# The second convolution of a pre-activation binary block, one step nearer to the first

## The chip, the cores and the metric

The kernel runs on one core of a Trainium2 chip. The metric is device time in microseconds (us), the median of several executions. The core has TensorE (PE in the profile; PEld is its weight load), VectorE (DVE), ScalarE (ACT), GpSimd (POOL) and SyncE (SP), each with its own in-order queue; semaphores order work between them.

## The reference, cut to what matters

```python
def _gn(v, G=32, eps=1e-05):            # group norm: 4 channels x 32 x 32 pixels
    ...
    return ((g - m) / jnp.sqrt(s + eps)).reshape(v.shape)

def _pad(x):                            # one row below, one column at each side
    return jnp.pad(x, ((0, 0), (0, 0), (0, 1), (1, 1)))

def _L0_conv_ref(x, w1, gamma1, ..., w2, gamma2, ...):
    out = _pad(x)
    out = _conv(bsign(out), bsign(w1))              # 2 x 3 taps, 128 -> 128 channels
    out = jax.nn.relu(_bn(out, gamma1, beta1, mean1, var1))
    out = _pad(out)
    out = _conv(bsign(out), bsign(w2))
    out = _bn(out, gamma2, beta2, mean2, var2) + x
    return jax.nn.relu(out)

x = x + _L0_conv_ref(_gn(x), ...)                   # x: (32, 128, 32, 32) float32
```

Both convolutions take signs only, of the activations and of the weights.

## The kernel before, in words

The 128 channels are the partitions, and the work unit is one image of 1024 pixels (all 32 images stay in SBUF, tile `xs`). A loop over steps `t` runs on every engine, written out by hand; in a step each engine works at several images at once, each at another stage.

Stages of image i, with the function that does each:

- Loads (SP) run ahead by themselves. VectorE takes `moments` and `aggregate` of image t + 6; once in four images `fold` (five small instructions, in the steps with t % 4 == 2) makes group sums, and POOL's `scalars` and `bias` make mean, rstd and scales for four images in the steps around.
- First convolution: ScalarE's `sign` writes the signs (tile `planes`). VectorE's `differences(0, i)` makes even minus odd rows (tile `diffs`). TensorE's `shared(0, i)` does three matmuls of 128x128 by 128x512 with summed weights, ScalarE's `seed(0, i)` copies that bank to the second one, and `own(0, i)` does six matmuls on the differences. Every fourth image (and the first four) is *plain*: no seed and no differences, `shared` and `own` are six matmuls each (line 700).
- `threshold(i)` (ScalarE, line 286) turns the first convolution's sums into the signs for the second.
- Second convolution: `differences(1, i)` on VectorE, `shared(1, i)`, `seed(1, i)` and `own(1, i)` as above. For images 25 to 28 VectorE does the seed (`late_seed`, line 423).
- `residual(i)` (VectorE, two instructions, line 414; four half ones, line 406, for the last image) writes scale times sums plus x into `u`; `relu(i)` (ScalarE, line 313 or 309); `add_input(i)` adds `u` to `xs`, for even images with four POOL adds (line 649), for odd ones with one accumulating DMA that POOL issues (line 640). For the last five images POOL adds the first half and VectorE's `finish` (line 437) the second. SP stores each image when it is complete.

In step t, before, the orders are: TensorE `shared(0, t)`, `own(1, t - 3)`, `shared(1, t - 2)`, `own(0, t)`; ScalarE `threshold(t - 1)`, `seed(0, t)`, `sign(t + 1)`, `seed(1, t - 2)`, `relu(t - 4)`; VectorE `differences(1, t - 1)`, the fold where there is one, half the moments, `residual(t - 3)`, the other half, `differences(0, t + 1)`, `aggregate`; POOL its scalars and `add_input(t - 5)`. The first four steps of VectorE are listed apart in `early`.

Waits that matter here: `shared(1, i)` needs `threshold(i)` and, since it writes the bank of image i - 2, `residual(i - 2)`; `own` needs its differences and its seed; `threshold(i)` needs `own(0, i)`; `residual(i)` needs `own(1, i)`, the scales of its batch, and that image i - 4 was added (`u` has four slots); POOL's adds wait until a named `differences(1, ...)` is done. `sum_taps` (three one-column matmuls into a bank of the second convolution) and VectorE's copy of it to `tap_shift` come once; `shared(1, 1)` and POOL's `bias(0)` wait for the copy.

Of the kernel before, what the change touches and what calls it, by code (L numbers as in the profile page):

```python
# [15 lines left out]
BATCH = 4  # L16
# [5 lines left out]
def bass_preact_binary_conv(nc, x, w, prm, out):  # L22
# [12 lines left out]
    B, C, H, W = x.shape  # L35
# [25 lines left out]
    with ExitStack() as ctx:  # L61
# [150 lines left out]

            return 0 <= i < B

        END = B + 4
        @block.sync
        def _(sp):
            def load(j):
# [29 lines left out]
        @block.scalar  # L248
        def _(act):
            act.dma_start(prm_sb[:], prm).then_inc(prm_loaded, 16)  # L250
            act.wait_ge(w_loaded[0], 16)
            nc.scalar.activation(w_sign[:, 0], w_raw[:, 0], ACT.Sign).then_inc(w_signed, 1)
            act.wait_ge(cleared, CLEARS)

            def sign_w2():

                act.wait_ge(w_loaded[1], 16)
                act.wait_ge(sign_ready, 1)
                nc.scalar.activation(w_sign[:, 1], w_raw[:, 1], ACT.Sign, scale=th_sign[:]).then_inc(w_signed, 1)

            def sign(i):

                if not has(i):
                    return
                if i < len(LAST_CHAIN) * BATCH:
                    act.wait_ge(scal_step, chain_scals(chain_of(i)) + 1)
                else:
                    act.wait_ge(scal_step, scals(i // BATCH) + 1)
                if i >= SLOTS[0]:
                    act.wait_ge(conv_done[0], i - SLOTS[0] + 1)  # L270
                nc.scalar.activation(even_odd(planes[0][:, i % BATCH]), by_parity(image(i)), ACT.Sign,  # L271
                                     bias=neg_mean[:, i:i + 1]).then_inc(planes_ready[0], 1)

            def threshold(i):

                if not has(i):
                    return
                q = i % 2
                act.wait_ge(conv_done[0], i + 1)
                if i == 0:  # L280
                    act.wait_ge(threshold_ready, 1)
                    act.wait_ge(pads_ready, 2)
                if i >= 2:
                    act.wait_ge(shared_done[1], i - 1)
                    act.wait_ge(diffs_ready[1], i - 1)
                nc.scalar.activation(even_odd(planes[1][:, q]), acc[0][:, q].rearrange("p e (r c) -> p e r c", c=W),  # L286
                                     ACT.Sign, bias=th_bias[:]).then_inc(planes_ready[1], 1)

            def seed(l, i):

                if not has(i):
                    return
                if plain(l, i):
                    return
                if l == 1 and i in range(*SEEDS):
                    return
                sums = bank(l, i)
                act.wait_ge(shared_done[l], paired(l, i))
                nc.scalar.copy(sums[:, 1, :], sums[:, 0, :]).then_inc(seeded[l], 1)  # L299

            def relu(i):

                if not has(i):
                    return
                act.wait_ge(bias_ready, i // BATCH + 1)
                if i == B - 1:
                    for h in range(HALVES):
                        act.wait_ge(tail_u, h + 1)
                        nc.scalar.activation(u[:, i % BATCH, half(h)], u[:, i % BATCH, half(h)], ACT.Relu, bias=z_bias[:, i:i + 1],
                                             scale=rstd[:, i:i + 1]).then_inc(tail_v, 1)  # L310
                    return
                act.wait_ge(u_ready, i + 1)
                nc.scalar.activation(u[:, i % BATCH, :], u[:, i % BATCH, :], ACT.Relu, bias=z_bias[:, i:i + 1],  # L313
                                     scale=rstd[:, i:i + 1]).then_inc(v_ready, 1)

            for t in range(-1, END):
                threshold(t - 1)
                seed(0, t)
                sign(t + 1)
                if t == 0:  # L320
                    sign_w2()
                seed(1, t - 2)
                relu(t - 4)

        @block.vector
        def _(dve):
# [126 lines left out]
            def early(t):  # L453
# [13 lines left out]
                elif t == 1:  # L467
# [8 lines left out]
                    differences(1, 0)  # L476
                    early_moments(4, 1)
                elif t == 2:
                    early_moments(5)
                    early_aggregate(4)  # L480
                    differences(1, 1)
                    early_aggregate(5)
                    for n in range(FOLD):
                        early_fold(3, n)
                        if n % 2:
                            early_moments(6, n // 2)

                    dve.wait_ge(taps_summed, 1)
                    nc.vector.tensor_copy(tap_shift[:], acc[1][:, 1, 0, 0:1]).then_inc(tap_shift_ready, 1)
                elif t == 3:  # L490
                    differences(1, 2)
                    early_aggregate(6)
                    early_moments(7)
                    residual(0)
                    early_aggregate(7)
                    for n in range(FOLD):
                        early_fold(4, n)
                        if n % 2:
                            early_moments(8, n // 2)

            def step(t):
# [16 lines left out]
                if folding:  # L518
                    fold(3, *chain)
                    fold(4, *chain)  # L520
                if t == B + 2:
                    finish(B - 3)
                residual(t - 3)
                if t - 2 in range(*SEEDS):
                    late_seed(t - 2)
                moments(1, t + AHEAD)
                differences(0, t + 1)
                aggregate(t + AHEAD)
                if B - TAIL <= t - 4 < B - 3:
                    finish(t - 4)  # L530
                if t == B + 3:
                    finish(B - 1)

            for t in range(END):
# [3 lines left out]
        def _(pool):  # L538
# [94 lines left out]
            def add_input(i, h0, h1):  # L633
# [7 lines left out]
                    return  # L641
                if h0 == 0:
                    pool.wait_ge(v_ready, i + 1)
                    pool.wait_ge(diffs_ready[1], min(i + 5, B))
                    if (i + 5) % BATCH == 2 and 2 * BATCH <= i + 7 < B:
                        pool.wait_ge(fold_step, folds((i + 7) // BATCH) + 2)
                for h in range(h0, min(h1, ADDS // HALVES) if i >= B - TAIL else h1):
                    xi = image(i)[:, half(h, ADDS)]
                    nc.gpsimd.tensor_tensor(xi, xi, u[:, i % BATCH, half(h, ADDS)], ALU.add).then_inc(out_ready, 1)  # L649
# [8 lines left out]
            for t in range(END + 1):  # L658
# [8 lines left out]
                elif 2 <= b < NB and t % BATCH == 1:  # L667
                    scalars(b, 6, SCAL)
                    bias(b)
                add_input(t - 5, 0, 2)  # L670
                if 2 <= b < NB and t % BATCH == 2:
                    scalars(b, 0, 1)
                add_input(t - 5, 2, ADDS)

        @block.tensor
        def _(pe):
# [65 lines left out]

            for t in range(END):
                shared(0, t)
                if t >= B:
                    shared(1, t - 2)
                    own(1, t - 3)
                else:
                    own(1, t - 3)
                    shared(1, t - 2)  # L750
                own(0, t)
                if t == 1:
                    sum_taps()


# [23 lines left out]
```

## Time and profile before

| | us |
| --- | --- |
| median of 3 runs | 158.41 (158.38 to 158.76) |
| the profiled execution, as timed | 158.7 |
| its span in the profile | 156.9 |
| TensorE busy | 142.1 (91%) |
| VectorE busy | 142.7 (91%) |
| ScalarE busy | 133.4 (85%) |
| POOL busy | 98.0 (62%) |

The span is the time from the first to the last recorded event of the profiled execution; 1.8 us of its time lie around it. The granted TensorE clock is full in every slice with matmuls. A busy share is an average over stages, so the rows further down are of single stretches. In the timeline a row starts with its start and its length in us, and a merged row has a count (x6); where an instruction stood behind another at its engine, its length includes some overlap.

### The profile page before, as it was taken

The page shows a single profiled execution, that of the slowest core. Times are in us where ns is not written, and L with a number is a line of the kernel's source. Part 1 is how long each engine was busy: PE and PEld are TensorE (multiplying, and loading weights), DVE is VectorE, ACT ScalarE, POOL GpSimd, SP SyncE. Part 2 cuts the span into 40 slices and gives each one's busy share as a digit, 9 for nine tenths or more (in the row PEclk, how much of TensorE's full clock was granted, in tenths as well). Part 3 has the DMA queues.
Part 4 walks back from the last instruction along what each step waited for, and adds up shares of the span by engine and source line. Part 5 has one row for each costly group of instructions (what it writes and reads, how often), then busy time and mean ns, then how long its engine had stood idle before and what let it go on. Part 6 is the DMA issues. An engine that isn't in the chain of part 4 may idle for free.

```text
span 156.9 us, 2339 instructions
## 1 busy us (share of the span) xinstructions
PE 142.1 (91%) x625; PEld 60.2 (38%) x625; DVE 142.7 (91%) x288; ACT 133.4 (85%) x150; POOL 98.0 (62%) x193
## 2 busy tenths in 40 slices
PE   7977799999899979999999999999999999999900
PEld 2223344434344424444444444444444434444300
DVE  2689999999999969999999999999999899997992
ACT  3427866899979999799999999999999999997860
POOL 0654721756489527893489439872889288927890
PEclk9999999999999999999999999999999999999995
DMA  5999999999999999469637855668366934693877
GB/s 151 305 418 414 387 399 411 410 382 394 277 380 417 307 267 367 161 119 334 194 140 134 291 114 243 139 233 187 140 196 186 281 143 150 148 316 57 353 285 298
DMA packets 12396, 41.31 MB, mean 263 GB/s; under 512 B 1504, under 2 KB 1504, under 8 KB 12384
## 3 DMA queue, kind: packets, MB, share of 16 engines
q1 hardware_dynamic: 10368, 34.35, 56.2%
q0 software_dynamic: 1872, 6.82, 22.6%
q8 instruction: 5, 0.08, 0.2%
q14 instruction: 7, 0.06, 0.1%
q10 hardware_dynamic: 144, 0.00, 0.1%
HBM read 17.57 MB, written 16.78 MB: 219 GB/s over the span
## 4 chain that ended last, share of the span: by engine, by line
PE 55%; DVE 19%; DMA 10%; issue 5%; POOL 4%; ACT 3%; SPq 1%; DVEq 1%; POOLq 0%; ACTq 0%
PE acc L739 31%; PE acc L721 16%; PE acc L700 9%; DVE bn L343 6%; DMA xs<-u 6%; DVE u L414 5%; DMA xs<-x 4%; DVE xs L437 2%; DVE diffs L388 2%; POOL xs L649 2%; ACT planes L286 1%; DVE stat L352 1%; DVE u L406 1%; ACT u L313 1%; ACT planes L271 1%
## 5 line engine op out<-in xcount | busy, mean ns | idle before, releaser
L739 PE MATMUL acc<-diffs,w_sign 128*128 128x512 bf16 x324 | 80.0, 383 | 0.8 <-DVE diffs L388 0.6
L649 POOL TENSOR_TENSOR xs<-xs,u 128x256 f32<-128x256 f32 x64 | 47.4, 773 | 22.3 <-DVE diffs L388 22.3
L739 PEld LDWEIGHTS acc<-diffs,w_sign 128*128 128x128 bf16 x324 | 30.8, 97 | 42.7 <-DVE diffs L388 4.0
L343 DVE BATCH_NORM_STATS2 bn<-xs 128x6 f32<-128x512 f32 x64 | 42.9, 679 | 3.4 <-DMA xs<-x 3.4
L721 PE MATMUL acc<-planes,w_sum 128*128 128x512 bf16 x162 | 44.5, 383 | 1.4 <-DVE u L414 1.4
L388 DVE TENSOR_TENSOR diffs<-planes 128x1088 bf16<-128x1088 bf16 x54 | 42.9, 794 | 2.4 <-ACT planes L286 2.0
L414 DVE SCALAR_TENSOR_TENSOR u<-acc,y_scale,xs 128x512 f32<-128x512 f32 x62 | 43.2, 738 | 1.6 <-DMA xs<-u 1.4
L271 ACT ACTIVATE planes<-xs,neg_mean 128x1024 bf16<-128x1024 f32 x32 | 36.9, 1154 | 3.8 <-POOL neg_mean L572 2.9
L313 ACT ACTIVATE u<-u,z_bias,rstd 128x1024 f32<-128x1024 f32 x31 | 38.5, 1242 | 0.9 <-DVE u L414 0.9
L286 ACT ACTIVATE planes<-acc,th_bias 128x1024 bf16<-128x1024 f32 x32 | 35.6, 1113 | 2.4 <-PE acc L700 1.5
L299 ACT COPY acc<-acc 128x512 f32<-128x512 f32 x50 | 29.4, 589 | 6.8 <-PE acc L721 6.8
L700 PE MATMUL acc<-planes,w_sign 128*128 128x512 bf16 x120 | 29.1, 383 | 3.4 <-ACT planes L271 3.4
L721 PEld LDWEIGHTS acc<-planes,w_sum 128*128 128x128 bf16 x162 | 15.7, 98 | 21.7 <-ACT planes L286 2.4
L700 PEld LDWEIGHTS acc<-planes,w_sign 128*128 128x128 bf16 x120 | 11.4, 97 | 18.5 <-ACT planes L271 3.1
L640 POOL DMA_DIRECT2D xs<-u x13 | 11.9, 916 | 1.8 <-POOL rstd L614 1.8
L604 POOL TENSOR_TENSOR neg_mean<-gstat,neg_share 128x4 f32<-128x4 f32 (+1 forms) x8 | 1.5, 192 | 16.7 <-DVE gstat L372 16.7
L614 POOL TENSOR_TENSOR rstd<-gtmp,neg_half 128x4 f32<-128x4 f32 x8 | 8.7, 1089 | 0.7
L683 PE MATMUL acc<-warm 128*128 128x512 bf16 x16 | 6.3, 578 | 1.2 <-DVE warm L327 1.2
L352 DVE BATCH_NORM_AGGREGATE stat<-bn 128x2 f32<-128x12 f32 x32 | 6.5, 204 | 0.3
L616 POOL TENSOR_TENSOR gtmp<-gtmp,rstd 128x4 f32<-128x4 f32 x8 | 6.2, 777 | 0.2
L437 DVE TENSOR_TENSOR xs<-xs,u 128x512 f32<-128x512 f32 x6 | 5.3, 890 | 1.0 <-ACT u L313 1.0
L612 POOL TENSOR_SCALAR gtmp<-gtmp 128x4 f32<-128x4 f32 x8 | 4.4, 554 | 0.7
(60 smaller groups left out, 44.3 us busy)
## 6 DMA issues: line engine op xcount, KB each, us to landing
xs<-x SPq DMA_DIRECT2D x31, 512.0 KB, 5.5
out<-xs SPq DMA_DIRECT2D x27, 512.0 KB, 3.1
xs<-u POOLq DMA_DIRECT2D x13, 512.0 KB, 5.7
out<-xs SPq DMA_DIRECT2D x10, 256.0 KB, 2.3
w_raw<-w SPq DMA_DIRECT2D x2, 384.0 KB, 6.3
xs<-x SPq DMA_DIRECT2D x2, 256.0 KB, 3.2
prm_sb<-prm ACTq DMA_DIRECT2D x1, 4.0 KB, 3.1
```

Source lines behind the costliest of these rows:

```text
L271: nc.scalar.activation(even_odd(planes[0][:, i % BATCH]), by_parity(image(i)), ACT.Sign, bias=neg_mean[:, i:i + 1]).then_inc(planes_ready[ ...
L286: nc.scalar.activation(even_odd(planes[1][:, q]), acc[0][:, q].rearrange("p e (r c) -> p e r c", c=W), ACT.Sign, bias=th_bias[:]).then_inc ...
L299: nc.scalar.copy(sums[:, 1, :], sums[:, 0, :]).then_inc(seeded[l], 1)
L313: nc.scalar.activation(u[:, i % BATCH, :], u[:, i % BATCH, :], ACT.Relu, bias=z_bias[:, i:i + 1], scale=rstd[:, i:i + 1]).then_inc(v_ready, 1)
L343: ins = nc.vector.bn_stats(bn6[:, i % BATCH, h, :], image(i)[:, half(h)])
L388: nc.vector.tensor_tensor(diffs[l][:, q].rearrange("p e r c -> p e (r c)"), even, odd, ALU.subtract).then_inc(diffs_ready[l], 1)
L414: ins = nc.vector.scalar_tensor_tensor(out=by_parity(u[:, i % BATCH, :])[:, e], in0=sums[:, e, :].rearrange("p (r c) -> p r c", c=W), scal ...
L640: pool.dma_start(image(i), u[:, i % BATCH, :], accum_op=ALU.add).then_inc(x_added[i % BATCH], 16)
L649: nc.gpsimd.tensor_tensor(xi, xi, u[:, i % BATCH, half(h, ADDS)], ALU.add).then_inc(out_ready, 1)
L700: ins = nc.tensor.matmul(acc[0][:, i % 2, e, :], w_sign[:, 0, g * KW + k, :], row[:, :, k:k + W], start=(g + k == 0), stop=(g == 1 and k = ...
L721: ins = nc.tensor.matmul(sums[:, 0, :], w_sum[:, l, k, :], planes[l][:, i % SLOTS[l], EROWS:EROWS + HR, k:k + W], start=(k == 0), stop=(k ...
L739: ins = nc.tensor.matmul(sums[:, e, :], w_sign[:, l, e * KW + k, :], diffs[l][:, q, e, :, k:k + W], start=False, stop=(k == KW - 1), skip_ ...
```

## The change

All of the second convolution is one image closer: on TensorE `own(1, t - 2)` and `shared(1, t - 1)`, on ScalarE `seed(1, t - 1)` and `relu(t - 3)`, on VectorE `residual(t - 2)` and the late seeds, on POOL `add_input(t - 4)` with its gates renumbered. The loop ends a step earlier. On TensorE `own(0, t)` is the last of every step from the third on, also behind the last image of the first convolution; in the first two steps it stays ahead. VectorE's `tap_shift` copy goes from the end of its third step to that step's start, and `residual(0)` and `residual(1)` go to the early steps.

```diff
-        END = B + 4
+        END = B + 3
...
-                seed(1, t - 2)
-                relu(t - 4)
+                seed(1, t - 1)
+                relu(t - 3)
...
                 elif t == 2:
+                    dve.wait_ge(taps_summed, 1)
+                    nc.vector.tensor_copy(tap_shift[:], acc[1][:, 1, 0, 0:1]).then_inc(tap_shift_ready, 1)
                     early_moments(5)
...
-
-                    dve.wait_ge(taps_summed, 1)
-                    nc.vector.tensor_copy(tap_shift[:], acc[1][:, 1, 0, 0:1]).then_inc(tap_shift_ready, 1)
+                    residual(0)
                 elif t == 3:
...
-                    residual(0)
+                    residual(1)
...
-                if t == B + 2:
+                if t == B + 1:
                     finish(B - 3)
-                residual(t - 3)
-                if t - 2 in range(*SEEDS):
-                    late_seed(t - 2)
+                residual(t - 2)
+                if t - 1 in range(*SEEDS):
+                    late_seed(t - 1)
...
-                if B - TAIL <= t - 4 < B - 3:
-                    finish(t - 4)
-                if t == B + 3:
+                if B - TAIL <= t - 3 < B - 3:
+                    finish(t - 3)
+                if t == END - 1:
                     finish(B - 1)
...
-                    pool.wait_ge(diffs_ready[1], min(i + 5, B))
-                    if (i + 5) % BATCH == 2 and 2 * BATCH <= i + 7 < B:
-                        pool.wait_ge(fold_step, folds((i + 7) // BATCH) + 2)
+                    pool.wait_ge(diffs_ready[1], min(i + 4, B))
+                    if (i + 4) % BATCH == 2 and 2 * BATCH <= i + 6 < B:
+                        pool.wait_ge(fold_step, folds((i + 6) // BATCH) + 2)
...
-                add_input(t - 5, 0, 2)
+                add_input(t - 4, 0, 2)
                 if 2 <= b < NB and t % BATCH == 2:
                     scalars(b, 0, 1)
-                add_input(t - 5, 2, ADDS)
+                add_input(t - 4, 2, ADDS)
...
                 shared(0, t)
-                if t >= B:
-                    shared(1, t - 2)
-                    own(1, t - 3)
+                if t < 2:
+                    own(0, t)
+                    if t == 1:
+                        sum_taps()
+                    shared(1, t - 1)
                 else:
-                    own(1, t - 3)
-                    shared(1, t - 2)
-                own(0, t)
-                if t == 1:
-                    sum_taps()
+                    own(1, t - 2)
+                    shared(1, t - 1)
+                    own(0, t)
```

## Rows read from the trace of the kernel before

**Rows 1.** The page's busy times: us (share of the span) x instructions.
```profile
PE 142.1 (91%) x625; PEld 60.2 (38%) x625; DVE 142.7 (91%) x288; ACT 133.4 (85%) x150; POOL 98.0 (62%) x193
```

**Rows 2.** Windows: stretch, length, then each engine's busy us (x instructions), clock, DMA.
```profile
core 0: us, PE busy (x) PEld busy (x) DVE busy (x) ACT busy (x) POOL busy (x), PEclk, DMA share, GB/s
...
16.50:30.00 13.50, 13.46 (x62) 5.94 (x63) 12.93 (x36) 9.60 (x11) 6.20 (x16) 1.00 1.02 401
30.00:40.00 10.00, 9.51 (x43) 3.93 (x42) 9.90 (x22) 10.00 (x13) 5.73 (x12) 1.00 1.01 383
...
77.36:94.06 16.70, 16.70 (x77) 7.22 (x75) 16.35 (x33) 16.44 (x20) 11.45 (x21) 1.00 0.64 186
```

**Rows 3.** The chain that ended last, in order of time: start, us, what.
```profile
91.90 0.66 PE acc L721 x3
92.57 1.49 PE acc L739 x6
...
128.13 1.48 PE acc L739 x6
```

**Rows 4.** Timeline of a third paired step: start, us, engine, line, operation.
```profile
90.78 1.11 ACT L286 ACTIVATE planes<-acc,th_bias 128x1024 bf16<-128x1024 f32 x1
...
91.74 0.82 PE L721 MATMUL acc<-planes,w_sum 128*128 128x512 bf16 x3
...
91.80 0.71 DVE L388 TENSOR_TENSOR diffs<-planes 128x1088 bf16<-128x1088 bf16 x1
```

**Rows 5.** Timeline of the first steps.
```profile
16.54 1.50 PE L700 MATMUL acc<-planes,w_sign 128*128 128x512 bf16 x6 [1.32 <-ACT planes L271]
...
18.54 2.81 PE L700 MATMUL acc<-planes,w_sign 128*128 128x512 bf16 x12
...
18.73 0.57 ACT L299 COPY acc<-acc 128x512 f32<-128x512 f32 x1 [0.21 <-PE acc L721]
...
20.06 1.12 ACT L286 ACTIVATE planes<-acc,th_bias 128x1024 bf16<-128x1024 f32 x1 [0.76 <-PE acc L700]
...
21.21 0.73 DVE L388 TENSOR_TENSOR diffs<-planes 128x1088 bf16<-128x1088 bf16 x1 [0.33 <-ACT planes L286]
```

**Rows 6.** DMA issued at 36.36 us: size, us from issue to landing.
```profile
xs<-u POOLq DMA_DIRECT2D x1, 512.0 KB, 8.9
```

**Rows 7.** Timeline, POOL and VectorE around the first accumulating DMAs.
```profile
30.60 0.20 POOL L631 TENSOR_TENSOR z_bias<-mean_shift,z_shift 128x4 f32<-128x4 f32 x1
...
36.36 1.12 POOL L640 DMA_DIRECT2D xs<-u  x1
...
42.16 1.39 DVE L414 SCALAR_TENSOR_TENSOR u<-acc,y_scale,xs 128x512 f32<-128x512 f32 x2
...
46.71 0.97 POOL L640 DMA_DIRECT2D xs<-u  x1 [0.31 <-POOL rstd L614]
...
49.84 1.39 DVE L414 SCALAR_TENSOR_TENSOR u<-acc,y_scale,xs 128x512 f32<-128x512 f32 x2
...
56.47 1.41 DVE L414 SCALAR_TENSOR_TENSOR u<-acc,y_scale,xs 128x512 f32<-128x512 f32 x2 [1.35 <-DMA xs<-u]
```

**Rows 8.** Timeline around 127 us, single adds of POOL and differences of VectorE.
```profile
126.23 0.73 POOL L649 TENSOR_TENSOR xs<-xs,u 128x256 f32<-128x256 f32 x1 [2.13 <-DVE diffs L388]
...
127.89 1.02 DVE L388 TENSOR_TENSOR diffs<-planes 128x1088 bf16<-128x1088 bf16 x1
...
128.28 1.21 POOL L649 TENSOR_TENSOR xs<-xs,u 128x256 f32<-128x256 f32 x1
```

**Rows 9.** Timeline of the end: the last threshold, and VectorE.
```profile
143.89 1.11 ACT L286 ACTIVATE planes<-acc,th_bias 128x1024 bf16<-128x1024 f32 x1
...
145.67 1.40 DVE L414 SCALAR_TENSOR_TENSOR u<-acc,y_scale,xs 128x512 f32<-128x512 f32 x2
...
147.78 1.40 DVE L414 SCALAR_TENSOR_TENSOR u<-acc,y_scale,xs 128x512 f32<-128x512 f32 x2
...
149.70 0.86 DVE L406 SCALAR_TENSOR_TENSOR u<-acc,y_scale,xs 128x256 f32<-128x256 f32 x2
...
152.30 1.70 DVE L437 TENSOR_TENSOR xs<-xs,u 128x512 f32<-128x512 f32 x2
```

## The prediction

> **What bounds the kernel now.** I read the busy shares first [rows 1]: TensorE and VectorE are each busy 91% of the span and ScalarE 85%, so no engine alone can be called the limit, and an average won't do. The windows come next [rows 2]: in the middle, four images take 16.70 us, and in them TensorE is busy all the time, VectorE 16.35 us and ScalarE 16.44 us. The chain of waits tells what TensorE needs by itself [rows 3]: three matmuls take 0.66 us, so six take 1.32; a paired step is 3 + 6 + 3 + 6 matmuls, 3.96 us, a plain one (every fourth) 4.62 us, and four images 3 x 3.96 + 4.62 = 16.50 us. The other 0.2 us is a wait in the third paired step: own(0, 19) starts at 92.57 us, a little behind the 91.90 + 0.66 that stand ahead of it, since VectorE's differences for it end at 91.80 + 0.71 = 92.51 us [rows 3, 4]. So in the middle three engines are within 2% of full, and the change does no less work on any of them. It can win or lose in three places: at the start, in what the shorter distance makes late, and at the end.
>
> **The change part by part.** In every step each engine keeps its order; only the image of the second convolution is one higher. The instructions of each engine stay the same in number, and END is one smaller. The sum is made against the profiled execution (span 156.9 us, 158.7 us as timed, 0.3 us above the median of 158.41) and carried to the median as a difference.
>
> *Start, +1.3 us for the first convolution.* Before, own(0, 2) starts at 18.54 us, right behind shared(1, 0): the row has twelve matmuls, which are own(0, 2) and shared(0, 3) [rows 5]. After, shared(1, 0) falls into the 1.32 us that TensorE waits ahead of 16.54 us, shared(0, 2) still ends at 16.54 + 1.32 = 17.86 us, and then own(1, 0) (1.32) and shared(1, 1) (0.66) go ahead of own(0, 2): it starts at 19.84 us, 1.30 later. Their inputs are there: ScalarE copies seed(1, 0) behind the sign that ended at 16.5 us (a copy takes 0.57), then threshold(1) runs from 16.9 to 18.0 us, ahead of shared(1, 1) at 19.18. So threshold(2) moves from 20.06 to 21.36 us and differences(1, 2) from 21.21 to 22.51 us [rows 5]. VectorE does residual(0) in that time (two of 0.7 us), so no work is lost, but what follows for the first convolution is 1.3 us late, and VectorE can't catch up: it is busy 12.93 of 13.50 us and then 9.90 of 10.00 us [rows 2]. The tap copy is now ahead of VectorE's moments(5), and its wait with it, for sums that TensorE makes before its idle time at 16.54 us; I cost this at nothing, with differences(1, 1)'s own wait for threshold(1) as cover (without it, one matmul group, 0.2 us). Bounds of this part: 1.0 to 1.6 us.
>
> *The accumulating DMAs, -1.35 + 0.9 = -0.45 us.* For odd i, residual(i) waits for the DMA that adds image i - 4. Both move by a step, and POOL's queue turns over: its DMA issues fall into odd steps and its groups of four adds into even ones. Before, the DMA of image 3 is issued at 46.71 us while loads still run, and residual(7) waits 1.35 us for it, until 56.47 us [rows 7]. That of image 1 takes 8.9 us from 36.36, to 45.3 us, and nothing waits [rows 6, 7]. After, POOL comes to image 1 behind add(0), which starts when bias(1) ends (30.60 + 0.20 + 1.3 = 32.1 us) and needs some 3.5 us: issue at 35.6 to 36.0, landing at 44.5 to 44.9 us. residual(5) is then wanted where residual(4) stood, 42.16 + 1.3 to 1.7 = 43.5 to 43.9 us: a new stall of about 1.0 us, of which I take 0.9 since TensorE is in a long run then. Image 3 is issued near 42.7 us, behind add(2) and three scalars, 4 us earlier; at some 9.3 us it lands at 52.0, and residual(7) is wanted where residual(6) stood, 49.84 + 2 = 51.9 us: that stall goes [rows 7]. Bounds: -1.35 (nothing in its place) to +0.6 us (both stall). The Trainium skill, page "DMA: Bandwidth & Descriptors", section "Anatomy of one DMA — SWDGE (gpsimd) path", puts a DMA issued by GpSimd at 2.0 us plus its bytes at 436 GB/s, an estimate of 3.2 us for these 512 KB. By that no residual would wait and the sum would be 0.9 us lower; the row of 8.9 us disagrees while the loads run.
>
> *The lock between GpSimd and VectorE, 0 us.* Where one of POOL's adds meets VectorE's differences, the one that comes second waits: a difference took 1.02 us instead of 0.71, and the add behind it 1.21 instead of 0.73 [rows 4, 8]. Before, the adds of an odd step run into the differences at that step's end once in four images (about 0.5 us). After, the adds of a plain step do the same (0.5 us); those of the folding step begin behind the second fold, are split by the scalar for the mean and reach some 0.1 us into differences(0, t + 1). The meetings move rather than add up. Bounds: -0.5 us, if the old ones only fall away, to +1.0 us, two differences behind adds in the crowded steps 4 to 8. The Trainium skill, page "SBUF — State Buffer", section "SBUF: two separate sides", has this as an exclusive lock that is held for a whole instruction and blocks the other fully. By that every meeting costs up to one add, which speaks against a change that moves all adds to other steps; the same mechanism is a rival below.
>
> *The shorter distance, +0.15 us.* shared(1, t - 1) now needs threshold(t - 1), which waited for the last products of the step before. TensorE has shared(0, t) and own(1, t - 2) in between, 0.66 + 1.32 = 1.98 us; ScalarE needs 1.11. In the last paired step ScalarE is late: threshold(18) runs from 90.78 to 91.89 us, and the shared of that step starts at 91.74 us [rows 4]: 0.15 to 0.2 us of wait. Behind it own(0, 19) waited 0.17 us for its differences anyway [rows 3], so 0.03 us per four images remains. With a little for the adds of the folding step I take 0.15 us over the four rounds left. Bounds: 0 to 0.8 us (four times 0.2, nothing hidden). Behind a waiting shared stand own(0, t) and, on ScalarE, the next threshold. own(1, t - 2) needs differences of the step before, done some 2 us ahead: no cost.
>
> *The end, -1.6 us.* Before, threshold(31) ends at 143.89 + 1.11 = 145.00 us, and VectorE then has differences(1, 31), residual(29), finish(28), residual(30), finish(29), residual(31), finish(30) and finish(31), to 152.30 + 1.70 = 154.0 us [rows 9]: 9.0 us. After, residual(29) and finish(28) (145.67 to 147.78, 2.1 us) are done before. But image 31 has its own chain: shared(1, 31) starts only behind threshold(31) (0.05 + 0.66 + 0.17), then seed(1, 31) 0.6 and own(1, 31) 1.5, so residual(31) can't start before 3.05 us; and relu(29), behind that seed on ScalarE, holds finish(29), which makes it 3.4 us. From residual(31) to the end it is 149.70 to 154.0 = 4.3 us, as before. 3.4 + 4.3 = 7.7, a gain of 1.3 us. The late seeds on VectorE come a step earlier too, and with them goes the 0.3 us that TensorE loses to them in the steps around 128.13 us, where six matmuls show 1.48 us [rows 3]. Bounds: -2.1 (no wait of VectorE for image 31) to -1.0 us (the late seeds cost the same, and POOL's halves hold a store).
>
> Sum: +1.3 - 0.45 + 0 + 0.15 - 1.6 = -0.6 us, **157.8 us** on the median of 158.41.
>
> **The rivals.** (1) *The whole end is kept*: no stall takes the place of the removed one, because the DMA of image 1 is faster against fewer loads, or TensorE's run hides it. For it: after 40 us TensorE, not VectorE, has the least idle time. Against: 8.9 us [rows 6]. It gives 1.3 - 1.35 + 0.15 - 1.6 = -1.5, 156.9 us. (2) *No net change*: the pipeline has a step less, but the first convolution runs late by as much, as all engines are full and only the order of images was exchanged. With the stall at 1.1 us, 0.1 of lock and 0.4 us of waits in the middle the sum is 1.3 - 0.25 + 0.1 + 0.4 - 1.6 = -0.05, 158.4 us. (3) *Slower, by the lock*: add(0), whose gate stood behind differences(1, 4), now runs beside differences(0, 5) and differences(1, 4), each of which loses 0.4 to 0.5 us as at 127.89 us [rows 8], 1.0 in all, and the add of the folding step costs another 0.15 us in three rounds, because own(0, t + 1) already waits for exactly the differences that it meets. 1.0 + 0.45 on top of the forecast's -0.6 is +0.85, 159.3 us. It is slower from 0.6 us of new blocking that nothing hides. Against: the old meetings of add(0) with differences(0, 6) and differences(1, 5) fall away.
>
> **How the numbers follow.** A difference of 0.3% (0.48 us: 157.93 or 158.89) is about what a measurement of this kernel can tell from no change. The forecast, 157.3 to 157.9, has 0.32; rival 1 has 0.20; rival 2, 158.0 to 158.8, 0.28; rival 3 0.20. Faster: 0.32 + 0.20 = 0.52, the same 0.28, slower 0.20. The likeliest case's own range is 157.3 to 157.9; the range reaches past rival 1 by some of the end's bound and takes in most of rival 3: 156.5 to 159.2.
>
> **What would show it.** At the start own(0, 2) at 19.8 us and differences(1, 2) near 22.5. Near 44 us residual(5) behind an idle time of 0.5 to 1.3 us on VectorE, put down to the DMA, and none at residual(7). Rounds of four images at 16.7 to 16.8 us, with a short wait of the shared group for threshold in the last paired step. From the end of threshold(31) to VectorE's last finish 7.7 us instead of 9.0. Wrong would be: rounds above 16.9 us, differences of 1 us and more twice in each round, or residual(31) waiting for own(1, 31) by over 0.5 us.

## The result and the profile after

| | us |
| --- | --- |
| before, median of 11 runs beside the changed kernel | 158.44 (157.88 to 160.29) |
| after, median of 11 runs | 159.54 (158.70 to 160.62) |
| after / before | 1.0078 [1.0044, 1.0112] |
| the profiled execution of after, as timed / its span | 159.85 / 158.0 |

The kernel became slower by 0.8%, where a gain of 0.4% was forecast; 159.54 lies above the range. The ratio leaves out executions in a slower state, over 1.5% above the fastest of their kernel, so it is not the quotient of the medians. The page of the profile after, its busy times (us, share of the span, instructions):

```profile
PE 142.6 (90%) x625; PEld 59.5 (38%) x625; DVE 142.0 (90%) x288; ACT 133.1 (84%) x150; POOL 101.3 (64%) x193
```

Beside [rows 1], VectorE is busy 0.7 us less, ScalarE 0.3 us less, POOL 3.3 us more and TensorE 0.5 us more. Busy shares do not show where the 1.1 us between the medians went. The windows after, with the columns of [rows 2] (stretch, length, busy us and instructions of PE, PEld, DVE, ACT and POOL, clock, DMA):

```profile
30.00:40.00 10.00, 9.38 (x42) 3.83 (x41) 9.93 (x20) 10.00 (x13) 7.49 (x11) 1.00 0.99 371
79.15:95.88 16.73, 16.70 (x76) 7.13 (x75) 16.38 (x33) 16.44 (x20) 11.91 (x21) 1.00 0.65 189
```

The round of four images in the middle takes 16.73 us with TensorE busy 16.70, as before. The middle is therefore not the place. From 30 to 40 us POOL is busy 7.49 us where [rows 2] had 5.73, and TensorE 9.38 us where it had 9.51. To place the loss I read the starts of ScalarE's threshold rows (line 286) in both timelines, counted from the start of `sign(2)` (15.33 us before, 15.58 us after), which leaves out when the first loads came, and took the differences by stretch:

| stretch | before | after | change | forecast |
| --- | --- | --- | --- | --- |
| `sign(2)` to `threshold(4)` | 14.28 | 15.61 | +1.33 | +1.3 |
| `threshold(4)` to `threshold(7)` | 12.91 | 13.40 | +0.49 | 0 (the lock) |
| 7 to 12 | 23.10 | 22.80 | -0.30 | -0.45 (the DMAs) |
| 12 to 24 | 50.12 | 50.19 | +0.07 | +0.15 |
| 24 to 31 | 28.15 | 28.79 | +0.64 | -0.3 (late seeds, part of the end) |
| start of `threshold(31)` to the last finish | 10.11 | 8.71 | -1.40 | -1.3 |
| sum | 138.67 | 139.50 | +0.83 | -0.6 |

The other 0.25 us of the difference of the spans is `sign(2)` itself, which came later with the first loads; in the runs below it lies anywhere from 14.55 to 15.81 us, with nothing changed ahead of it, so all are read from `sign(2)`. The table compares one execution of each kernel, but where nothing in them was changed its stretches repeat in the runs below: 4 to 7 takes 12.88 to 12.91 us in three traces with the order of before, and 13.40 and 13.42 in two with that of after; 24 to 31 takes 28.79 or 28.80 in six traces with the late seeds of after. Only 7 to 12, and less often 12 to 24, vary, with the waits for DMAs in them.

The start and the end went as forecast. The first timeline of after answers [rows 5]:

```profile
20.11 2.81 PE L700 MATMUL acc<-planes,w_sign 128*128 128x512 bf16 x12
...
21.63 1.12 ACT L286 ACTIVATE planes<-acc,th_bias 128x1024 bf16<-128x1024 f32 x1 [0.75 <-PE acc L700]
...
22.78 0.72 DVE L388 TENSOR_TENSOR diffs<-planes 128x1088 bf16<-128x1088 bf16 x1 [0.28 <-ACT planes L286]
```

From `sign(2)`, `own(0, 2)` starts at 4.53 us instead of 18.54 - 15.33 = 3.21, so 1.32 us later (1.30 were forecast), and `threshold(2)` 1.32 us later. The end of after answers [rows 9]:

```profile
146.37 1.11 ACT L286 ACTIVATE planes<-acc,th_bias 128x1024 bf16<-128x1024 f32 x1
...
147.51 0.73 DVE L388 TENSOR_TENSOR diffs<-planes 128x1088 bf16<-128x1088 bf16 x1 [0.32 <-ACT planes L286]
...
150.77 0.87 DVE L406 SCALAR_TENSOR_TENSOR u<-acc,y_scale,xs 128x256 f32<-128x256 f32 x2
...
153.38 1.70 DVE L437 TENSOR_TENSOR xs<-xs,u 128x512 f32<-128x512 f32 x2
```

From the end of `threshold(31)`, 147.48 us, to the last finish at 155.08 us it is 7.6 us (7.7 were forecast, 9.0 before); `residual(31)` starts 3.29 us behind that threshold (3.4). What was forecast wrongly lies between. The stretch of the first adds, which answers [rows 7] and [rows 8]:

```profile
32.59 3.75 POOL L649 TENSOR_TENSOR xs<-xs,u 128x256 f32<-128x256 f32 x4 [0.22 <-issue]
...
32.80 1.09 DVE L388 TENSOR_TENSOR diffs<-planes 128x1088 bf16<-128x1088 bf16 x1
...
33.93 1.12 DVE L388 TENSOR_TENSOR diffs<-planes 128x1088 bf16<-128x1088 bf16 x1
...
33.95 1.50 PE L739 MATMUL acc<-diffs,w_sign 128*128 128x512 bf16 x6 [0.46 <-DVE diffs L388]
...
36.28 1.10 POOL L640 DMA_DIRECT2D xs<-u  x1
...
45.68 1.41 DVE L414 SCALAR_TENSOR_TENSOR u<-acc,y_scale,xs 128x512 f32<-128x512 f32 x2 [1.37 <-POOL gtmp L612]
...
53.44 1.41 DVE L414 SCALAR_TENSOR_TENSOR u<-acc,y_scale,xs 128x512 f32<-128x512 f32 x2
```

The four adds of `add_input(0)` start at 32.59 us, and both differences that run beside them take 1.1 us instead of 0.7; TensorE waits 0.46 us for the first. Before, one difference meets these adds, a step later:

```profile
35.87 1.13 DVE L388 TENSOR_TENSOR diffs<-planes 128x1088 bf16<-128x1088 bf16 x1
```

The DMA of image 1 is issued behind these adds and takes 9.3 us, as the answer on DMAs for it says (KB, us from issue to landing):

```profile
xs<-u POOLq DMA_DIRECT2D x1, 512.0 KB, 9.3
```

It lands at 36.28 + 9.3 = 45.6 us, and `residual(5)` starts at 45.68 behind 1.37 us of idle time. The row puts the idle time down to a POOL scalar at line 612, but no wait of `residual(5)` goes to that instruction; the landing fits, and in `e1_seeds`, whose order is the same up to there, the row names the DMA (1.17 us). `residual(7)` at 53.44 no longer waits, but only just: image 3's DMA, issued at 44.35 us, takes 9.0 us and lands at 53.35. And the late seeds, around [rows 3]'s last row:

```profile
122.94 0.73 DVE L388 TENSOR_TENSOR diffs<-planes 128x1088 bf16<-128x1088 bf16 x1
...
124.57 1.38 DVE L414 SCALAR_TENSOR_TENSOR u<-acc,y_scale,xs 128x512 f32<-128x512 f32 x2
...
125.00 0.82 PE L721 MATMUL acc<-planes,w_sum 128*128 128x512 bf16 x3
...
125.87 0.69 DVE L423 COPY acc<-acc 128x512 f32<-128x512 f32 x1
...
126.71 1.48 PE L739 MATMUL acc<-diffs,w_sign 128*128 128x512 bf16 x6 [0.88 <-DVE acc L423]
...
128.02 0.82 PE L721 MATMUL acc<-planes,w_sum 128*128 128x512 bf16 x3
```

In step 26 VectorE has the last fold between `differences(1, 25)` at 122.94 and `residual(24)` at 124.57, and then, new, a late seed (line 423). It ends at 126.56 us, and TensorE, which needs it for `own(1, 25)`, waits 0.88 us. Before, the first late seed stands a step later:

```profile
127.24 0.82 PE L721 MATMUL acc<-planes,w_sum 128*128 128x512 bf16 x3
...
127.29 0.69 DVE L423 COPY acc<-acc 128x512 f32<-128x512 f32 x1
...
128.13 1.48 PE L739 MATMUL acc<-diffs,w_sign 128*128 128x512 bf16 x6
```

Three matmuls take 0.66 us and six 1.32 from start to start, so TensorE's idle time can be read from the starts alone. Before, it is 128.13 - 127.24 - 0.66 = 0.23 us here, 0.06 at the next late seed and 0.11 ahead of them: 0.40 us from `threshold(24)` to `threshold(31)`. After, it is 126.71 - 125.00 - 0.66 = 1.05 us at this one place and nothing elsewhere. The difference is 0.65 us, which is the table's +0.64.

### The profile page after: what moved, and what is told of

It is laid out like the page before. It is cut to its first block, busy times and chain, and to the rows that moved or that the text cites. A ratio compares the mean times of both kernels' runs of the same rounds, so it can differ in the third digit from the quotient of the medians.

```text
span 158.0 us, 2339 instructions
## 1 busy us (share of the span) xinstructions
PE 142.6 (90%) x625; PEld 59.5 (38%) x625; DVE 142.0 (90%) x288; ACT 133.1 (84%) x150; POOL 101.3 (64%) x193
## 4 chain that ended last, share of the span: by engine, by line
PE 53%; DMA 17%; DVE 15%; issue 5%; POOL 4%; ACT 2%; SPq 1%; DVEq 1%; POOLq 0%; ACTq 0%
PE acc L739 30%; DMA xs<-x 17%; PE acc L721 16%; PE acc L700 7%; DVE u L414 5%; DVE bn L343 4%; DVE diffs L388 3%; POOL xs L649 2%; ACT u L313 2%; DVE xs L437 1%; DVE u L406 1%; ACT planes L286 1%; POOL xs L640 1%; DVE stat L352 1%; POOL gtmp L608 0%
## 5 line engine op out<-in xcount | busy, mean ns | idle before, releaser
L649 POOL TENSOR_TENSOR xs<-xs,u 128x256 f32<-128x256 f32 x64 | 48.1, 776 | 28.8 <-DVE stat L364 16.4
L343 DVE BATCH_NORM_STATS2 bn<-xs 128x6 f32<-128x512 f32 x64 | 42.7, 677 | 3.7 <-DMA xs<-x 3.7
L388 DVE TENSOR_TENSOR diffs<-planes 128x1088 bf16<-128x1088 bf16 x54 | 42.2, 784 | 2.8 <-ACT planes L286 2.6
L286 ACT ACTIVATE planes<-acc,th_bias 128x1024 bf16<-128x1024 f32 x32 | 35.6, 1111 | 2.5 <-PE acc L739 1.5
L721 PEld LDWEIGHTS acc<-planes,w_sum 128*128 128x128 bf16 x162 | 15.1, 97 | 21.9 <-ACT planes L286 4.0
L614 POOL TENSOR_TENSOR rstd<-gtmp,neg_half 128x4 f32<-128x4 f32 x8 | 9.2, 1150 | 0.7
L616 POOL TENSOR_TENSOR gtmp<-gtmp,rstd 128x4 f32<-128x4 f32 x8 | 5.1, 635 | 0.2
L608 POOL TENSOR_TENSOR gtmp<-neg_mean 128x4 f32<-128x4 f32 x8 | 4.4, 556 | 0.7
```

Of the source, the lines that this page charges most:

```text
L343: ins = nc.vector.bn_stats(bn6[:, i % BATCH, h, :], image(i)[:, half(h)])
L388: nc.vector.tensor_tensor(diffs[l][:, q].rearrange("p e r c -> p e (r c)"), even, odd, ALU.subtract).then_inc(diffs_ready[l], 1)
L721: ins = nc.tensor.matmul(sums[:, 0, :], w_sum[:, l, k, :], planes[l][:, i % SLOTS[l], EROWS:EROWS + HR, k:k + W], start=(k == 0), stop=(k ...
```

## The experiments

Each kernel ran beside the kernel before; ratios are to it. "By the trace" means the stretches of the table, from `sign(2)`. The intervals of `e1_seeds`, `e2_dma1` and `e5b_start` overlap that of the changed kernel, so what these three gained over it rests on their traces; those of `e3_dma13`, `e4_all` and `e8_seeds3` lie clear of it. Where a kernel has three lines more, line 721 is 724 in it and 739 is 742.

**The late seeds.** The first experiment undoes the change of their steps, the second makes it in the kernel before, where step 26 then has a late seed as in the changed kernel.

```diff
-    SEEDS = (B - 7, B - 3)
+    SEEDS = (B - 6, B - 2)
```

> The changed kernel with the late seeds put back into the steps they had before (images 26 to 29 instead of 25 to 28, so VectorE makes them in steps 27 to 30, and none in step 26, the one with the last fold). Theory 'late seed in the folding step': TensorE's idle time of 0.88 us ahead of own(1, 25) at 126.7 us, put down to the copy at line 423, goes, nothing of over 0.3 us takes its place, and the kernel gains 0.7 to 1.0 us: 158.5 to 158.8 us, against 159.5 for the changed kernel. Rival 'the step is full anyway': ScalarE does seed(1, 25) in step 26, its threshold(26) comes 0.5 us later and TensorE waits for that instead: gain under 0.3 us, 159.3 us or more.

```diff
-    SEEDS = (B - 7, B - 3)
+    SEEDS = (B - 8, B - 4)
```

> The kernel before with its late seeds one step earlier (images 24 to 27 instead of 25 to 28, so that VectorE makes one in step 26, the step of the last fold), and nothing else. Theory 'late seed in the folding step': the same idle time of TensorE as in the changed kernel, some 0.9 us behind the copy at line 423, appears in step 27, and from threshold(24) to threshold(31) it takes 28.5 to 28.9 us instead of 28.15: slower than before by 0.3 to 0.8 us. Rival 'it needs the shorter distance too': no change over 0.2 us.

`b1_seeds`: 1.0042 [1.0004, 1.0081], and its stretch from 24 to 31 is 28.93 us, 0.78 longer than before. The wait is the one of the changed kernel:

```profile
120.73 1.38 DVE L414 SCALAR_TENSOR_TENSOR u<-acc,y_scale,xs 128x512 f32<-128x512 f32 x2
...
122.03 0.69 DVE L423 COPY acc<-acc 128x512 f32<-128x512 f32 x1
...
122.86 1.48 PE L739 MATMUL acc<-diffs,w_sign 128*128 128x512 bf16 x6 [1.01 <-DVE acc L423]
```

So a seed on VectorE in the folding step costs TensorE a wait of 1 us whichever distance the second convolution has. `e1_seeds`: 1.0038 [1.0003, 1.0072]; the stretch is 28.44 us, 0.35 less than after, half at most of what I had expected. A wait of 0.31 us behind a late seed is left one step on, and ahead of it the weights of a shared group wait 0.55 us for `threshold`, since ScalarE has that copy again:

```profile
126.35 0.33 PEld L721 LDWEIGHTS acc<-planes,w_sum 128*128 128x128 bf16 x3 [0.55 <-ACT planes L286]
...
129.47 1.48 PE L739 MATMUL acc<-diffs,w_sign 128*128 128x512 bf16 x6 [0.31 <-DVE acc L423]
```

By starts TensorE is idle 0.20 us at the first of these rows and 0.47 at the second, 0.67 in all against 0.40 before. That is the 0.29 us by which the stretch stays above the 28.15 of before.

**The first adds.** Add(0) meets the differences because its gate moved up by one. First the old gate for image 0 alone:

```diff
-                    pool.wait_ge(diffs_ready[1], min(i + 4, B))
+                    pool.wait_ge(diffs_ready[1], min(i + 4 if i else 5, B))
```

> The changed kernel with one gate put back: the adds of image 0 wait for differences(1, 4) again, POOL's order is as in the changed kernel, so the DMA of image 1 still comes behind them. Theory 'lock': threshold(4) to threshold(7) falls from 13.40 to about 12.95 us, as in e2_dma1, so that 0.45 us is shown to be the lock alone; but the DMA of image 1 is issued later by some 0.3 us, so residual(5) waits 1.8 us and more instead of 1.37 and threshold(7) to threshold(12) loses 0.4 to 0.7 us: no net change at threshold(12), within 0.3 us. Rival 'the DMA's delay was the lock's doing': residual(5)'s wait shrinks too, and 0.5 us or more is won.

1.0143 [1.0090, 1.0196], well outside of what was expected. The lock's part came out for the most (4 to 7 is 13.10 us, 0.30 less than after; the meeting's two differences are back at 0.71 and 0.67 us, but two later ones beside adds take 1.13 and 0.90), but 7 to 12 takes 25.77 us, 2.97 more:

```profile
33.67 3.27 POOL L649 TENSOR_TENSOR xs<-xs,u 128x256 f32<-128x256 f32 x4 [2.34 <-DVE diffs L388]
...
36.89 1.11 POOL L640 DMA_DIRECT2D xs<-u  x1
...
46.81 1.41 DVE L414 SCALAR_TENSOR_TENSOR u<-acc,y_scale,xs 128x512 f32<-128x512 f32 x2 [3.83 <-DMA xs<-u]
```

From `sign(2)` at 14.55 us, the adds of image 0 start 2.1 us later than after and so the DMA of image 1 behind them 1.6 us later; it takes 9.8 us instead of 9.3, and `residual(5)`, wanted 0.3 us earlier without the lock, waits 3.83 us, 2.46 more than after (1.6 + 0.5 + 0.3). The early gate costs the changed kernel 0.3 us and saves it this. The next one has the gate and issues image 1's DMA ahead of image 0's adds:

```diff
-                    pool.wait_ge(diffs_ready[1], min(i + 4, B))
+                    pool.wait_ge(diffs_ready[1], min(i + 4 if i else 5, B))
...
-                add_input(t - 4, 0, 2)
+                if t == 4:
+                    add_input(1, 0, 2)
+                if t != 5:
+                    add_input(t - 4, 0, 2)
```

> The changed kernel with POOL's order of step 4 changed: the accumulating DMA of image 1 is issued ahead of the adds of image 0, and these get back their old gate behind differences(1, 4). Theory 'a chain of two DMAs': the 1.09 and 1.12 us of differences(0, 5) and (1, 4) go back to 0.7 each, residual(5)'s idle time of 1.37 us goes, but the DMA of image 3 (issue bound by relu(3), 9 us under the loads) then holds residual(7) by about 1.0 us: net gain 0.5 to 1.0 us, 158.5 to 159.0 us. Rival 'only the first DMA matters': no new stall at residual(7), gain 1.5 to 2.0 us, 157.5 to 158.0 us. Rival 'TensorE hides it': gain under 0.3 us.

1.0024 [0.9990, 1.0059]. The stretch from 4 to 7 is 12.93 us, 0.47 less than after and as long as before:

```profile
31.98 1.12 POOL L640 DMA_DIRECT2D xs<-u  x1
...
32.36 0.71 DVE L388 TENSOR_TENSOR diffs<-planes 128x1088 bf16<-128x1088 bf16 x1
...
33.10 0.68 DVE L388 TENSOR_TENSOR diffs<-planes 128x1088 bf16<-128x1088 bf16 x1
...
52.32 1.41 DVE L414 SCALAR_TENSOR_TENSOR u<-acc,y_scale,xs 128x512 f32<-128x512 f32 x2 [1.24 <-DMA xs<-u]
```

Both differences are back at 0.7 us, and TensorE's idle time ahead of the products that need the first is 0.23 us by starts, where after has 0.63; so the +0.49 us was the lock at `add_input(0)`, 0.40 of it at this one place. `residual(5)` does not wait, but `residual(7)` does again, 1.24 us, for image 3's DMA; from 7 to 12 only 0.20 us are won. The stall had not gone with the change, it had moved from image 7 to image 5, and an early DMA of image 1 sends it back. Last, image 3 is added by POOL's adds instead of a DMA, on top of that edit and in the kernel before:

```diff
-            return i % 2 == 1 and i < B - TAIL
+            return i % 2 == 1 and i != 3 and i < B - TAIL
...
-                eng.wait_ge(x_added[i % BATCH], 16 * (i // BATCH + 1))
+                eng.wait_ge(x_added[i % BATCH], 16 * sum(by_dma(n) for n in range(i % BATCH, i + 1, BATCH)))
```

> As e2_dma1, and image 3 is added by POOL in four adds (step 7) instead of by an accumulating DMA. Theory 'a chain of two DMAs': neither residual(5) nor residual(7) waits, so the whole 1.37 us and the lock's 0.8 us come back but for what TensorE's own 16.5 us per four images already limits: gain 1.2 to 1.8 us, 157.7 to 158.3 us. Rival 'TensorE or ScalarE limit steps 5 to 11 anyway': no more than e2_dma1.

> The kernel before with image 3 added by POOL in four adds instead of by an accumulating DMA. Theory 'DMA under the loads': residual(7)'s idle time of 1.35 us goes, and threshold(7) to threshold(12) takes 22.0 us or less instead of 23.10: faster than before by 0.9 to 1.2 us, so that the changed kernel with both DMAs out of the way has no lead left over the same repair of the kernel before. Rival 'the adds cost as much by the lock': gain under 0.4 us.

`e3_dma13`: 0.9950 [0.9926, 0.9974], 7 to 12 in 21.83 us, 0.97 less than after: with both DMAs off the path the stall is gone, and 0.77 of it by image 3's part. `b2_add3`: 0.9994 [0.9965, 1.0023], 7 to 12 in 22.81, only 0.29 less than before, although no residual waits there. The four adds took the stall's place by the lock; they run beside these differences:

```profile
47.60 0.85 DVE L388 TENSOR_TENSOR diffs<-planes 128x1088 bf16<-128x1088 bf16 x1
...
48.58 1.04 DVE L388 TENSOR_TENSOR diffs<-planes 128x1088 bf16<-128x1088 bf16 x1
...
52.06 1.09 DVE L388 TENSOR_TENSOR diffs<-planes 128x1088 bf16<-128x1088 bf16 x1
...
53.19 1.13 DVE L388 TENSOR_TENSOR diffs<-planes 128x1088 bf16<-128x1088 bf16 x1
```

Together 4.11 us, where the same four took 3.32 in the kernel before (0.70, 0.72, 1.23, 0.67), and the fold's first instruction behind them took 0.68 us instead of 0.16: 1.3 us of VectorE for a stall of 1.35. That stall is not in every execution: `b1_seeds`, with the DMA and the order of before in this stretch, takes 21.74 us in its trace, and `residual(7)` does not wait.

**The start.** Can the 1.33 us be had back? The first kernel puts `own(0, 2)` ahead of the second convolution, as in the first two steps, and `residual(0)` a step later.

```diff
                             early_moments(6, n // 2)
-                    residual(0)
                 elif t == 3:
                     differences(1, 2)
+                    residual(0)
...
-                if t < 2:
+                if t < 3:
                     own(0, t)
                     if t == 1:
                         sum_taps()
+                    own(1, t - 2)
                     shared(1, t - 1)
```

> The changed kernel with its start undone in part: in step 2 TensorE does own(0, 2) ahead of own(1, 0) and shared(1, 1), and VectorE does residual(0) behind differences(1, 2) instead of ahead. Theory 'the lag is the price of the lead': threshold(2) comes back by 1.3 us, but from threshold(3) or (4) on the lag is the same, since the same groups then stand ahead of the later images; total within 0.3 us of the changed kernel (159.2 to 159.8). Rival 'the lag is a waste of the early order': the 1.3 us stay won and the kernel is at 158.2 us.

`e5_start`: 1.0204 [1.0158, 1.0251]; both expectations missed. `threshold(2)`, which was to come earlier, comes 0.48 us later than after from `sign(2)`:

```profile
18.57 1.15 ACT L271 ACTIVATE planes<-xs,neg_mean 128x1024 bf16<-128x1024 f32 x1
...
21.73 0.57 ACT L299 COPY acc<-acc 128x512 f32<-128x512 f32 x1 [2.01 <-PE acc L721]
...
22.21 1.12 ACT L286 ACTIVATE planes<-acc,th_bias 128x1024 bf16<-128x1024 f32 x1
```

ScalarE's queue has `seed(1, 1)` ahead of `threshold(2)`, the seed waits 2.01 us for `shared(1, 1)`, and that now stands behind `own(0, 2)`. So ScalarE's seed goes behind the threshold as well:

```diff
                 threshold(t - 1)
+                if t == 3:
+                    seed(1, 1)
                 seed(0, t)
...
-                seed(1, t - 1)
+                if t != 2:
+                    seed(1, t - 1)
```

> As e5_start, with ScalarE's queue mended: seed(1, 1) stands behind threshold(2) instead of ahead of it, where in e5_start ScalarE waited 2.0 us for the products of shared(1, 1) before it could do threshold(2). Theory 'the lag is the price of the lead': threshold(2) comes back to 4.7 us behind the sign (6.05 in the changed kernel), but from threshold(4) on the lag is that of the changed kernel (15.6) within 0.3 us, and the total within 0.4 us of it. Rival 'a waste of the early order': threshold(4) at 14.3 to 14.8 us and about 1 us faster.

`e5b_start`: 1.0042 [1.0007, 1.0076]. By the trace it takes 0.23 us less than after, as the theory had it. `threshold(2)` is 1.98 us earlier than after (4.07 us from `sign(2)`, where 4.7 was expected), but `threshold(3)` is at 10.98 us in both and `threshold(4)` at 15.61 in both. What was saved in step 2 is paid in step 3: by then TensorE has `own(1, 0)` and `own(1, 1)` behind it in either order. The 1.33 us is work moved to the front, six matmuls of 1.32 us; of the two other orders tried, neither had it back at `threshold(4)`.

**The order on TensorE.** The change has the first convolution's products last in a step; here they go ahead of the second's shared group.

```diff
                     own(1, t - 2)
-                    shared(1, t - 1)
                     own(0, t)
+                    shared(1, t - 1)
```

> The changed kernel with own(0, t) ahead of shared(1, t - 1) from step 2 on, so the first convolution's own products are no longer the last of a step. threshold(t) then starts 0.66 us earlier against TensorE, but seed(1, t - 1) has only shared(0, t + 1) (0.66 us, plain 1.32) to hide in, and takes 0.2 + 0.6 us, and ScalarE stands at it before its relu and the next threshold. Theory 'the order of the change is the right one for the short distance': TensorE waits for the seed in every paired step and rounds get 17.5 us and longer, 164 us or more in all. Rival 'threshold's distance was the cost in the middle': rounds fall to 16.5 to 16.7 us and it gains 0.2 to 0.8 us.

186.06 us, 1.1745 [1.1686, 1.1804]: the direction as expected, the size far larger. The waits (engine and line, what it waited for: us, times, longest):

```profile
ACT acc L299 <- PE acc L721: 35.6, 30, 2.3
...
PE acc L739 <- ACT acc L299: 21.4, 19, 1.2
```

`seed(1, t - 1)` stands ahead of ScalarE's `threshold(t)`. With its shared group at the end of a step it holds the threshold back in nearly every step: 30 waits of 1.2 us in the mean, where after has 11 of 0.7, and TensorE then waits for seeds 19 times (once after). With a distance of one and this order on ScalarE, `own(0, t)` is better last; the same edit with ScalarE's seed moved was not tried.

**Together.** The last two take the seeds' edit, the gate, the DMA of image 1 ahead and image 3 on POOL's adds in one kernel; the second of them leaves VectorE three late seeds.

```diff
-    SEEDS = (B - 7, B - 3)
+    SEEDS = (B - 6, B - 2)
...
-            return i % 2 == 1 and i < B - TAIL
+            return i % 2 == 1 and i != 3 and i < B - TAIL
...
-                    pool.wait_ge(diffs_ready[1], min(i + 4, B))
+                    pool.wait_ge(diffs_ready[1], min(i + 4 if i else 5, B))
...
-                add_input(t - 4, 0, 2)
+                if t == 4:
+                    add_input(1, 0, 2)
+                if t != 5:
+                    add_input(t - 4, 0, 2)
```

> e1_seeds and e3_dma13 together. Theory: the two places are far apart and their gains add: 2.0 to 2.7 us below the changed kernel, 156.8 to 157.5 us, about 1 us faster than the kernel before. Rival 'the middle takes it back' (three engines within 2% of full, a two-round loop of waits): the gain is the larger of the two alone, about 158.0 us.

```diff
-    SEEDS = (B - 6, B - 2)
+    SEEDS = (B - 5, B - 2)
```

> e4_all with the late seeds another step later (images 27 to 29, steps 28 to 30; ScalarE does seed(1, 26) itself). From threshold(24) to threshold(31) e4_all takes 28.43 us and the kernel before 28.15. Theory 'a late seed costs where VectorE is still full': the 0.31 us that TensorE waits behind the copy of image 26 goes and 28.1 to 28.3 us are left. Rival 'ScalarE is the one that is full': threshold(27) and (28) come later and it takes 28.6 us or more.

`e4_all`: 157.75 us, 0.9943 [0.9912, 0.9974], by the trace 1.79 us less than after and 0.96 less than before; 0.25 us above the range expected. It beats both kernels. `e8_seeds3`: 0.9944 [0.9904, 0.9985], the same. In it the wait of 0.31 us behind line 423, which `e4_all` has as `e1_seeds` had it, is gone, but the stretch from 24 to 31 stays at 28.39 us (28.43 in `e4_all`). ScalarE now makes `seed(1, 26)` itself, the copy in the middle of

```profile
125.25 1.11 ACT L286 ACTIVATE planes<-acc,th_bias 128x1024 bf16<-128x1024 f32 x1
...
127.81 0.59 ACT L299 COPY acc<-acc 128x512 f32<-128x512 f32 x1
...
129.47 1.11 ACT L286 ACTIVATE planes<-acc,th_bias 128x1024 bf16<-128x1024 f32 x1
```

so `threshold(27)` comes 4.22 us behind `threshold(26)`, where `e4_all` has 3.70. That is the rival's mechanism, at less than its price: the steps behind give it back. TensorE's idle time by starts is 0.61 us, 0.20 and 0.25 of it at shared groups that wait for `threshold`, against 0.67 in `e4_all` and 0.40 before. So the 0.24 us over the 28.15 us of before are waits for `threshold` and for the late seeds that are left. Over all, the trace of `e8_seeds3` is 0.39 us longer than that of `e4_all`, since `residual(9)` waits 0.86 us for a DMA.

## Why the prediction was wrong, step by step

- *Start, +1.3 us*: right, +1.33 us: one image's six matmuls (1.32 us) brought forward, which `e5b_start` could not win back.
- *The accumulating DMAs, -0.45 us*: -0.30 us, with the mechanism right in its first half, a stall at `residual(5)`. That `residual(7)` then doesn't wait was partly luck: image 3's DMA was issued at 44.35 us instead of near 42.7, and it lands in time only because the stall at `residual(5)` holds `residual(7)` back to 53.4 us; without that stall it waits 1.24 us (`e2_dma1`). The sizes: against `e3_dma13`, where neither waits (21.83 us from 7 to 12), the stall of before cost 1.27 us (1.35 taken) and the new one 0.97 (0.9 taken), in sum -0.30. The -1.35 was read from one execution: in the trace of `b1_seeds` the same DMA, issued at the same distance from `sign(2)` (31.36 us, 31.38 before), took 8.3 us instead of 9.6, and there was no stall to win. The issue came at the late end of what was worked out (36.28 us, 36.03 on the clock of before, for 35.6 to 36.0), the DMA took 9.3 us where I took 8.9, and the idle time of 1.37 us is above the 1.3 named as its most. The rule of the Trainium skill that would have no wait (page "DMA: Bandwidth & Descriptors", section "Anatomy of one DMA — SWDGE (gpsimd) path", an estimate of 3.2 us) does not hold in this stretch, and the measurement decides: the DMAs of images 1 and 3 took 9.3 and 9.0 us.
- *The lock, 0 us*: wrong, +0.49 us from 4 to 7. "The meetings move rather than add up" failed in the crowded steps: the meeting that was new (add(0) with two differences, 1.09 and 1.12 us) came ahead of `own(0, 5)`'s products, where TensorE waits 0.46 us for it. Before has one such meeting, a step later, and takes 12.91 us with it. That is rival 3's mechanism at about half of its price, shown by `e2_dma1`, which takes it away. Its other half, a lock in each round, did not come: 16.73 us. The Trainium skill's exclusive lock (page "SBUF — State Buffer", section "SBUF: two separate sides") agrees with these rows (1.09 and 1.12 us for 0.7) and with `b2_add3` (1.3 us more of VectorE).
- *The shorter distance, +0.15 us*: right within 0.1 us, +0.07 over three rounds.
- *The end, -1.6 us*: its tail was right (-1.40 for -1.3). The other part, -0.3 us for late seeds a step earlier, failed, by 0.9 us the largest miss. The 0.3 us was there to gain: by starts TensorE lost 0.23 and 0.06 us to the late seeds before, and these are gone after. But I took the steps a seed moves into for no worse than those it leaves, and did not look which step the first one falls in: step 26 has the last fold, where VectorE is latest. "One step earlier" put 0.69 us of VectorE ahead of a waiting TensorE: 1.05 us of idle time in place of 0.40, and so +0.64 us. `b1_seeds` makes the same loss in the kernel before (+0.78). Putting the seeds back returns 0.35 of it (`e1_seeds`).

The sum of the misses: late seeds +0.94, lock +0.49, DMAs +0.15, distance -0.08, tail -0.10, start +0.03: 1.43 us, from -0.6 to +0.83. So the steps that failed are the late seeds, put at a gain, and the lock, put at nothing. Rival 3 had the right sign and nearly the size, 159.3 us, but with another mechanism for most of it; its 159.3 also lies outside the range to 159.2 that was to take in most of it. Start and tail nearly cancel (+1.33, -1.40): the change moves the same 1.3 us of TensorE's work from the end to the front, and what is left of it is decided by what the moved steps meet.

## What to carry to other kernels

When a stage is moved by a step, list for each engine what the new step already holds, the rare work first (folds, first adds, hand-overs between engines): two rare pieces in one step cost more here than the whole shift could win. Read an engine's idle time from the starts of successive rows, beside a stretch where nothing waits: summed over the stretch from 24 to 31 it gave the measured change to 0.01 us. Before giving a removed stall as won, ask what now issues the transfer, and behind what: here it passed from image 7 to image 5 and back, and went when both DMAs were off the path.

## What was not expected of the hardware

- An accumulating DMA of 512 KB took 8.3 to 9.8 us wherever it was issued between 31 and 47 us, while loads run, and between 51 and 55 us, when the last load has been issued and stores run, still 6.6 us (`b2_add3`, at 54.85) to 10.2 us (`e2_dma1`, at 51.12). What sets the spread was not tried.
- A stall behind these DMAs is not steady from one execution to the next: `b1_seeds`, whose order is that of the kernel before up to step 26, took 21.74 us from 7 to 12 in its profile where before took 23.10: 1.3 us less for image 3's DMA (8.3 for 9.6), and 1.36 us less for the stretch. A DMA's gain of some tenths can't be read from one trace; the ratios carry that.
- Four adds moved to POOL in `b2_add3` cost VectorE 1.3 us by longer instructions, nearly the 1.35 us of the stall that they removed; in the changed kernel the same four adds won 0.77 us.
